# A pipelined stage from the message sums to the first graph convolution's rows, and Newton roots of three steps

## The edit

Each of the 8 x 128 products of a chunk lies in 256 columns side by side, and a last column of ones sums to the degree (257 columns in place of 4 x 65). One new function, `message_glue`, replaces the degree's root, the `node_product` of the messages, `normalise` and `ranges`. It takes the sums as two parts of 128 columns, with a weight block of 128 x 64 for each, into two product banks. Where a root is taken by Newton steps, three steps are made in place of four. The last two cuts become 5 and 4 tiles instead of 6 and 3, and `conv_glue` shifts the rows of a group one tile later and joins them after a cut's fifth tile (or its last, if that is earlier) instead of always after its last.

```diff
 EV, SRC, LO = 128, 131, 132
 AW = 260
+AU = 4 * 2 * MUL + 1
...
             def reduce(i, r):
@@ -696,14 +686,14 @@
 
                 products(i, r, 1, 0)
                 for j in range(4):
-                    add_chunk(c, dve, q, j, bins[j], AW, c.ps[:, j:j + 1, 0:AW])
+                    add_chunk(c, dve, q, j, bins[j], AU, c.ps[:, j:j + 1, 0:AU])
                     products(i, r, 1, j + 1)
                 if after(i, r, 1, RING):
                     hot(*after(i, r, 1, RING))
 
                     products(*after(i, r, 1, RING), 0, 0)
                 for j in range(4, G8):
-                    add_chunk(c, dve, q, j, bins[j], AW, c.ps[:, j:j + 1, 0:AW])
+                    add_chunk(c, dve, q, j, bins[j], AU, c.ps[:, j:j + 1, 0:AU])
                     if after(i, r, 1, RING):
                         products(*after(i, r, 1, RING), 0, j - 3)
             hot(0, 0)
@@ -722,9 +712,8 @@
                     if not (first(i) and r == 0):
 
                         pe.wait_ge(c.added.sem, q * G8 + (c.added.n + j - G8 + 1))
-                    pe.matmul(c.ps[:, j, 0:AW], c.hot[:, r % 2, j, :],
-                              s.prod[:, j, :, :].rearrange("p g u -> p (g u)"),
-                              start=True, stop=True).then_inc(c.mm.sem, 1)
+                    pe.matmul(c.ps[:, j, 0:AU], c.hot[:, r % 2, j, :],
+                              s.prod[:, j, 0:AU], start=True, stop=True).then_inc(c.mm.sem, 1)
             written_out(NG, product, RING)
     end_pass(c, RING)
...
 
-CUTS = (0, 8, 16, 24, 32, 40, 46, NT)
+CUTS = (0, 8, 16, 24, 32, 40, 45, NT)
 NCUT = len(CUTS) - 1
 
@@ -1110,13 +1099,15 @@
 def due(k, late=0):
 
     g, i = cut_of(k)
+    late = min(late, CUTS[g + 1] - CUTS[g] - 1)
     if g == 0 or i < late:
         return range(0)
     n, of = CUTS[g + 1] - CUTS[g] - late, CUTS[g] - CUTS[g - 1]
     return range(CUTS[g - 1] + (i - late) * of // n, CUTS[g - 1] + (i - late + 1) * of // n)
 
 
-def turn_tiles(c, s, pe, of, parts, weights, width, slots):
+def turn_tiles(c, s, pe, of, parts, weights, width, slots, apart=False):
+
 
     m = s.m
 
@@ -1134,8 +1125,9 @@
         if k >= slots:
             pe.wait_ge(m.taken.sem, m.taken.n + k - slots + 1)
         for a in range(parts):
-            last = pe.matmul(c.ps[:, 2 + k % slots, 0:width], s.ut4[:, k % 4, a * P:(a + 1) * P],
-                             weights[:, a * width:(a + 1) * width], start=a == 0, stop=a == parts - 1)
+            lo = a * width if apart else 0
+            last = pe.matmul(c.ps[:, 2 + k % slots, lo:lo + width], s.ut4[:, k % 4, a * P:(a + 1) * P],
+                             weights[:, a * width:(a + 1) * width], start=apart or a == 0, stop=apart or a == parts - 1)
         last.then_inc(m.multiplied.sem, 1)
         if k + 2 < NT:
             turn(k + 2)
@@ -1173,16 +1165,21 @@
 def cut_root(c, s, st, g):
 
     t = slice(CUTS[g], CUTS[g + 1])
-    pool, y, var, e = st.eng, c.rstd[:, t], c.mv[:, t, 1], s.newton[:, t]
-    pool.wait_ge(s.m.moments.sem, s.m.moments.n + g + 1)
-    for i in range(4):
-        st(pool.tensor_tensor(e, var, y, ALU.mult)).wait()
-        st(pool.tensor_tensor(e, e, y, ALU.mult)).wait()
-        st(pool.tensor_scalar(e, e, -0.5, 1.5, ALU.mult, ALU.add)).wait()
-        last = pool.tensor_tensor(y, y, e, ALU.mult)
-        if i < 3:
+    st.eng.wait_ge(s.m.moments.sem, s.m.moments.n + g + 1)
+    newton(st, c.rstd[:, t], c.mv[:, t, 1], s.newton[:, t]).then_inc(s.m.rooted.sem, 1)
+
+
+def newton(st, y, of, e):
+
+    eng = st.eng
+    for i in range(3):
+        st(eng.tensor_tensor(e, of, y, ALU.mult)).wait()
+        st(eng.tensor_tensor(e, e, y, ALU.mult)).wait()
+        st(eng.tensor_scalar(e, e, -0.5, 1.5, ALU.mult, ALU.add)).wait()
+        last = eng.tensor_tensor(y, y, e, ALU.mult)
+        if i < 2:
             st(last).wait()
-    last.then_inc(s.m.rooted.sem, 1)
+    return last
...
@@ -1269,11 +1266,11 @@
                 dve.wait_ge(m.multiplied.sem, m.multiplied.n + k + 1)
                 v.scalar_tensor_tensor(node(k), c.ps[:, 2 + k % slots, 0:HID], c.dinv[:, k:k + 1], s.b[l][:, :],
                                        ALU.mult, ALU.add).then_inc(m.taken.sem, 1)
-                for j in due(k, 2):
+                for j in due(k, 3):
                     shifted(j)
                 if i:
                     measure(k - 1)
-                if g >= 2 and k == CUTS[g + 1] - 1:
+                if g >= 2 and i == min(4, CUTS[g + 1] - CUTS[g] - 1):
                     join(g - 2)
+
+def message_glue(c, s, table):
+
+
+    nc = c.nc
+    v, m = nc.vector, s.m
+    node = lambda k: c.x[:, k, :]
+    with nc.Block() as block:
+
+        @block.tensor
+        def _(pe):
+            turn_tiles(c, s, pe, lambda k: c.acc[:, k, 0:HID], 2, s.lin2, 2 * MUL, 2, apart=True)
+
+        @block.scalar
+        def _(act):
+            def normal(k):
+                g, i = cut_of(k)
+                if i == 0:
+                    act.wait_ge(m.centred.sem, m.centred.n + g + 1)
+                nc.scalar.activation(node(k), node(k), ACT.Identity, scale=c.rstd[:, k:k + 1],
+                                     bias=c.mv[:, k, 0:1]).then_inc(m.part.sem, 1)
+
+            for k in range(NT):
+                bring_back(c, s, act, k, HID)
+                g, i = cut_of(k)
+                if g >= 2:
+                    n, of = CUTS[g + 1] - CUTS[g], CUTS[g - 1] - CUTS[g - 2]
+                    for j in range(i * of // n, (i + 1) * of // n):
+                        normal(CUTS[g - 2] + j)
+            for k in range(CUTS[NCUT - 2], NT):
+                normal(k)
+
+        @block.vector
+        def _(dve):
+            st = Steps(dve, c.dve)
+
+            def measure(k):
+                dve.wait_ge(m.taken.sem, m.taken.n + k + 1)
+                st(v.bn_stats(s.st6[:, k, :], node(k)))
+
+            def rows(g):
+                t = slice(CUTS[g], CUTS[g + 1])
+                dve.wait_ge(m.part.sem, m.part.n + CUTS[g + 1])
+                v.tensor_tensor(c.acc[:, t, 0:D], c.x[:, t, :], spread(c.dinv[:, t], D),
+                                ALU.mult).then_inc(m.joined.sem, 1)
+
+            st(v.tensor_scalar(s.degree[:, :], c.acc[:, :, AU - 1], 1.0, None, ALU.add)).wait()
+            st(v.tensor_scalar(s.guess[:, :], s.degree[:, :].bitcast(I32), 1, None, ALU.arith_shift_right)).wait()
+            v.tensor_scalar(c.dinv[:, :].bitcast(I32), s.guess[:, :], -1.0, ROOT_GUESS, ALU.mult,
+                            ALU.add).then_inc(m.fed.sem, 1)
+            for k in range(NT):
+                g, i = cut_of(k)
+                if i == 0 and g:
+                    measure(k - 1)
+                    cut_moments(c, s, st, g - 1, D, -1.0)
+                bank = 2 + k % 2
+                dve.wait_ge(m.multiplied.sem, m.multiplied.n + k + 1)
+                v.tensor_tensor(node(k)[:, 0:MUL], node(k)[:, 0:MUL], c.ps[:, bank, 0:MUL], ALU.add)
+                vec = node(k)[:, MUL:D].rearrange("p (u i) -> p i u", i=3)
+                v.tensor_tensor(vec, vec, c.ps[:, bank, MUL:D].rearrange("p (i u) -> p i u", i=3),
+                                ALU.add).then_inc(m.taken.sem, 1)
+                if i:
+                    measure(k - 1)
+                if g == 2 and i == 0:
+                    dve.wait_ge(m.back.sem, m.back.n + k)
+                    dve.wait_ge(m.fed.sem, m.fed.n + 2)
+                    st(v.tensor_scalar(s.ndinv[:, :], c.dinv[:, :], -1.0, None, ALU.mult))
+                if g >= 3 and i == 0:
+                    rows(g - 3)
+            measure(NT - 1)
+            cut_moments(c, s, st, NCUT - 1, D, -1.0)
+            for g in range(NCUT - 3, NCUT):
+                rows(g)
+
+        @block.gpsimd
+        def _(pool):
+            st = Steps(pool, c.pool)
+            pool.iota(s.wide, pattern=[[1, NCH]], base=0, channel_multiplier=0,
+                      allow_small_or_imprecise_dtypes=True)
+            pool.iota(s.narrow, pattern=[[1, P]], base=0, channel_multiplier=0,
+                      allow_small_or_imprecise_dtypes=True)
+            pool.wait_ge(m.fed.sem, m.fed.n + 1)
+            newton(st, c.dinv[:, :], s.degree[:, :], s.newton[:, :]).then_inc(m.fed.sem, 1)
+            pool.wait_ge(m.fed.sem, m.fed.n + 2)
+            for g in range(NCUT):
+                t = slice(CUTS[g], CUTS[g + 1])
+                cut_root(c, s, st, g)
+                pool.wait_ge(m.rooted.sem, m.rooted.n + g + 1)
+                pool.tensor_tensor(c.mv[:, t, 0], c.mv[:, t, 0], c.rstd[:, t], ALU.mult).then_inc(m.centred.sem, 1)
+
+        @block.sync
+        def _(sp):
+            for g in range(NCUT):
+                t = slice(CUTS[g], CUTS[g + 1] if g < NCUT - 1 else NB)
+                sp.wait_ge(m.joined.sem, m.joined.n + g + 1)
+                sp.dma_start(tiles(table, NB, D)[:, t, :], c.acc[:, t, 0:D]).then_inc(c.store.sem, 16)
+            sp.wait_ge(c.store.sem, c.store.n + 16 * NCUT)
+    c.store.n += 16 * NCUT
+    m.fed.n += 2
```

(93 more changed lines are left out.)

## The program it belongs to

```python
# first layer: messages summed over the edges of a node, then a linear map
ns = segment_sum(mid_scal, edge_dst) * inv             # N x 64
nv = segment_sum(mid_vec, edge_dst) * inv              # N x 64 x 3
out = concatenate([ns @ (w_lin2_s / fan), einsum('nui,uw->nwi', nv, w_lin2_v / fan)])
x = layernorm(x + out)
# second layer: four graph convolutions, the first three followed by norm and ELU
norm = dinv[src] * dinv[dst]                           # dinv = rsqrt(degree with self loop)
h = elu(layernorm(sigmoid(a) * (segment_sum((h @ W)[src] * norm, dst) + b)))
```

## Where the time went without the edit

| | us |
|---|---|
| time, median of 3 runs (lowest to highest) | 10167.17 (10166.1 to 10173.07) |
| the profiled execution's own time | 10193.51 |
| its span in the trace | 10191.7 |
| busy: PE (TensorE) / PEld (its weight loads) | 6004.4 / 4243.9 |
| busy: DVE (VectorE) / ACT (ScalarE) / POOL (GpSimd) | 5701.8 / 2635.3 / 6861.4 |
| mean granted TensorE clock | 0.779 of full speed |

### Its profile

How to read it: one execution, slowest core, us unless ns; L and a number is a source line. 1 busy time by engine, 2 the same in 40 slices (tenths; PEclk the granted TensorE clock), 3 DMA queues, 4 the chain that set the end, 5 groups by cost and what they waited for, 6 DMA issues and landing times. The chain is left out here.

```text
span 10191.7 us, 104956 instructions
## 1 busy us (share of the span) xinstructions
PE 6004.4 (59%) x23343; PEld 4243.9 (42%) x23343; DVE 5701.8 (56%) x15117; ACT 2635.3 (26%) x8724; POOL 6861.4 (67%) x7083
## 2 busy tenths in 40 slices
PE   0676745555766665666656666555554443477775
PEld 0343423333544443444434444333343333366664
DVE  9306047777455556555565555544443333599998
ACT  0332345555222223111121111100010000366663
POOL 0677757777177774777657775577767777177774
PEclk9999977777588886888878888777765555688886
DMA  7111123334022232333323333333332222222222
GB/s 260 50 58 48 58 76 99 102 102 91 25 52 52 52 50 73 100 101 101 83 85 100 100 100 72 94 101 100 100 78 52 53 52 52 35 48 48 48 48 39
DMA packets 350525, 773.48 MB, mean 76 GB/s; under 512 B 120740, under 2 KB 181816, under 8 KB 343336
## 3 DMA queue, kind: packets, MB, share of 16 engines
q0 software_dynamic: 251328, 600.99, 23.9%
q1 hardware_dynamic: 91176, 108.80, 3.8%
q10 hardware_dynamic: 7488, 57.94, 1.5%
HBM read 615.60 MB, written 151.68 MB: 75 GB/s over the span
## 5 line engine op out<-in xcount | busy, mean ns | idle before, releaser
L573 DVE TENSOR_TENSOR acc<-acc,ps 128x256 f32 (+3 forms) x4992 | 1886.4, 378 | 2885.3 <-PE ps L870 2430.2
L870 PE MATMUL ps<-rows,hot 128*128 128x256 f32 (+2 forms) x5824 | 1651.9, 444 | 1792.6 <-issue 947.9
L749 POOL DMA_INDIRECT rows<-table_gcn,index_dst x2080 | 2078.7, 999 | 676.2 <-issue 600.8
L870 PEld LDWEIGHTS ps<-rows,hot 128*128 128x128 f32 x5824 | 1285.6, 273 | 2226.2 <-issue 1232.7
L791 ACT ACTIVATE ut<-u,fld 128x128 f16<-128x128 f16 x1664 | 576.7, 393 | 2757.7 <-DVE u L828 2756.5
L749 POOL DMA_INDIRECT rows<-table_gat,index_dst x832 | 923.0, 1109 | 464.5 <-issue 253.2
L492 POOL DMA_INDIRECT dst_rows<-pay,acc x782 | 798.6, 1021 | 529.6 <-ACT pay L476 305.4
L749 POOL DMA_INDIRECT rows<-table_lin,index_dst x832 | 872.8, 1049 | 335.0 <-issue 239.5
L749 POOL DMA_INDIRECT rows<-table_mean,index_src x832 | 803.7, 966 | 258.4 <-issue 253.3
L725 PE MATMUL ps<-prod,hot 128*128 128x260 f32 x1664 | 626.4, 541 | 559.4 <-issue 365.5
L856 PE MATMUL ps<-prod,ut 128*128 128x416 f16 x3328 | 888.6, 399 | 0.0
(11 more groups left out here) (259 smaller groups left out, 9274.3 us busy)
## 6 DMA issues: line engine op xcount, KB each, us to landing
dst_rows<-pay ACTq DMA_DIRECT2D x52, 1088.0 KB, 31.5
fld<-dst_rows SPq DMA_DIRECT2D x104, 544.0 KB, 3.7
rows<-table_gcn,index_dst POOLq DMA_INDIRECT x2080, 2.5
table_gcn<-acc SPq DMA_DIRECT2D x15, 1024.0 KB
rows<-table_lin,index_dst POOLq DMA_INDIRECT x832
rows<-table_mean,index_src POOLq DMA_INDIRECT x832, 2.5
rows<-table_gat,index_dst POOLq DMA_INDIRECT x832
dst_rows<-pay,acc POOLq DMA_INDIRECT x782, 2.3
```

The lines of the kernel that those rows point to most:

```text
L573: c.nc.vector.tensor_tensor(to, to, product, ALU.add).then_inc(c.added.sem, 1)
L749: pool.indirect_dma_start(to(q, j), None, table, bass.IndirectOffsetOnAxis(ap=c.idx[k][:, t:t + 1], axis=0)).then_inc(c.gathered[q % per]. ...
L870: pe.matmul(c.ps[:, j % ahead, 0:used], c.hot[:, r % 2, j, :], row_of(c, s, r, j, used), start=True, stop=True).then_inc(c.mm.sem, 1)
```

## Timing with the edit

Change in run time: -1.5%.

| | us |
|---|---|
| before, median of 4 runs (lowest to highest) | 10166.64 (10163.7 to 10173.07) |
| after, median of 4 runs (lowest to highest) | 10018.15 (10010.69 to 10026.55) |
| ratio of the times, 95% interval | 0.9853 (0.9836 to 0.9870) |
| span of the profiled execution, before and after | 10191.7 and 10022.7 |

The kernel became about 148 us faster (132 to 167 us by the interval).

What follows compares the result with a forecast made beforehand. Where the change acts, the kernel was held bound by a stage that nothing overlaps, mostly TensorE at half clock. 110 us there plus 14 us in the convolution and residual stages made 124 us, so 10043 us, between 10022 and 10072.

Steps and rivals of the forecast that it cites:

- 110 us behind the messages: Stage from the messages' last sum to the first convolution's first gathered row: from 178.6 us to 68 us, giving back 110 us.
- 12 us in the convolution stages: Three convolution stages: shorter roots save at most 26 us, but later start, earlier join and other cut leave 12 us.
- 2 us in the residual stage: Stage after the fourth convolution: 2 us counted as gain.
- This part of the forecast: Behind the messages, TensorE busy for 138.7 us at half clock: the change halves transposes and products.
- The forecast of 68 us: New stage behind the messages: 64 us as after the fourth convolution, plus 4 us for added sums, self rows and degree's root.
- the terms for the convolution and residual stages: Gains outside the messages' stage: 12 us in the three convolution stages and 2 us in the residual one, 14 us together.
- the bound: Convolution stages: 21 waits for roots, each some 1.25 us shorter with three steps, at most 26 us.
- The remark on the schedule: Convolution and residual stages: the later start, the earlier join and the other cut move work more than they remove.
- The case for a slower time: New stage behind the messages: two product banks chain TensorE and VectorE, 2.8 us per tile as before; 10190 us; slower 0.01.
- the range that was forecast: Whole kernel's time: expected 10043 us, between 10022 and 10072 us.

## Review

### Why the kernel gained more than was forecast

The change made the kernel 148 us faster (10166.64 to 10018.15 us; interval 132 to 167 us). Forecast were 124 us: 110 us behind the messages, 12 us in the convolution stages, 2 us in the residual stage. By the traces it was 106.1, 21.2 and 5.2 us, and 6.8 us in a stage whose code did not change.

**The main cause is the stage behind the messages, and in it the layout of the sums.** With that stage alone and all else as before, the kernel took 10047.81 us beside 10170.75 us, and the stage 72.6 us in place of 178.6 us. With the side-by-side sums but the old parts in a row it took 96.9 us: of the 106 us at half clock, 82 us come from the layout and 24 us from one pipelined stage in place of four parts in a row. The layout acts through TensorE, which was busy for 137.8 of the 138.7 us of the old product loop. It halves TensorE's entries, from 12 to 6 per tile, while each lasts as long: 398 ns for 64 rows by 32 columns, 397 ns for 128 rows by 64 columns. The Trainium skill's page "TensorE: Matmul & The Clock Gate", section "LDWEIGHTS (loading the stationary operand)", says that a weight load's time goes by its columns and not by its rows. The traces agree: loads of 128 columns take 310 to 330 ns with 64 rows and 326 ns with 128. This part of the forecast was right in its mechanism.

**Its size: one clock assumed.** The forecast of 68 us came from the residual stage, 64 us at a mean granted clock of 0.79 of full, with 4 us added. In the trace of the kernel after the new stage ran at 0.52, nearly all of it at 1.2 GHz, and took 72.5 us, so that 4 us were missing. But with the old schedule and three-step roots, where this stage had the very same code as in the run with the stage alone, it took 57.4 us at 0.88 in place of 72.6 us at 0.52. The clock is thus worth 15 us here, and the term should have been two cases, 57 and 73 us; 68 us lies between them. Of the four traces with the new stage two have the low clock and two the high one. The four times of the kernel after lie in two pairs (10010.7 and 10011.8, 10024.5 and 10026.6 us), as far apart as these cases. Whether the lower pair had the full clock there is not shown: only one of the higher pair has a trace, the mean granted clocks of the whole executions do not differ (0.778 and 0.776 in the lower pair, 0.778 and 0.779 in the higher), and ten executions of the kernel before lie 43 us apart.

**The step that failed: the terms for the convolution and residual stages, 14 us where 26 us came.** In the three convolution stages VectorE idled 41.4 us for roots, and the forecast held that a shorter root could give back 26 us of them at most. It then counted less than half of that, because the later shifts and the other cut would move work more than they remove, and it put the residual stage at 2 us without a reason. The shorter roots alone, with the old schedule, gave 16.4 to 19.7 us in the convolution stages and 7.0 to 7.4 us in the residual one; their root waits fell by 23 us, so most of the bound came, and cutting it to 12 us was the mistake. The remark on the schedule was right for the schedule: with four-step roots it took 20 us of waits off the roots and put 13 us of waits on TensorE, and gave 1.4 to 4.7 us. But that is no reason to count less for the shorter root. Both together left 7.3 us of root waits out of 41.4 us, and raised the waits on TensorE from 24.9 to 36.8 us. The waits fell by 34.1 - 11.9 = 22.2 us, the stages by 21.2 us.

**What no step had.** The stage behind the mean pass fell from 195.9 and 194.8 us in two traces of before to 189.1 us, with the same instructions: one turn of VectorE's loop takes 3.44 us in place of 3.66 us. With 125 memsets ahead, which put this loop in the kernel before at the place it has after the change, the turn took 3.56 us and the stage 191.7 us. So the place of the code is a part of it, about half. What the rest is stays open; the loops of the other engines in that stage were not shifted.

**What was right.** No change of the passes shows: with the parts ahead and behind they sum to 9310 to 9356 us in three traces with the old stage behind the messages and the old layout, and to 9326 to 9348 us in the five with the new layout. The case for a slower time, two product banks that chain TensorE and VectorE at 2.8 us per tile, did not come: at half clock TensorE goes almost without gaps at 1.17 us per tile.

**The sum.** 106.1 + 21.2 + 5.2 + 6.8 = 139.3 us at half clock behind the messages, which would give 10027 us, inside the range that was forecast. The 9 us that put the median below it are not traced to a place. With the full clock behind the messages the sum would be some 154 us, so a mix of both clocks could give them; so could the passes, which scatter by more.

### What to carry to other kernels

Where TensorE is busy without gaps in products as small as these (32 or 64 columns), count its instructions, not its columns: fill the rows of the array and pack several small maps into one block of weights. Before counting on a wait, ask what the engine would wait for next. Here shortening what was waited for paid nearly in full, while postponing the waiter mostly moved the wait to the next releaser. Give a TensorE-bound stage two sizes, one for each granted clock, and compare single traces by stages, since the sum of long gather passes can differ by tens of us between two executions of one program; and take several traces of a stage before a gain of 4 us in it is believed.

### What the runs showed of the hardware

- TensorE's clock stayed at half (1.2 GHz, a granted clock of 0.50) through stretches in which the engine was busy with no gap above 0.1 us: from 2569 us to its last product at 2710 us in the kernel before, from 2564 us to its last product at 2620 us in that after. With the same code in that stage one execution got a mean of 0.52 and another 0.88, 72.6 or 57.4 us.
- In all four traces with the new stage it began at the full clock (1.00). In two the clock fell to 0.50 within its first 3 us, with TensorE busy; in the other two it stayed at 1.00 until 2606 and 2608 us, near the end of TensorE's work. In these two TensorE had gaps of up to 1 us on the way, and in one of them a gap of 3.9 us, in which the clock fell. What decides it was not found.
- A loop of the same 26 VectorE instructions turned in 3.66, 3.56 or 3.44 us with its place in the engine's code and something else that was not found; the difference lies in its idle time at the turn (0.45, 0.35 and 0.22 us).
